# Attention block with a sparse query choice: the maximum search issues differences three tiles ahead, and keeps all heads' means and maxima

## The diff under test

TensorE now issues the difference of tile t+3 ahead of the base of tile t, across heads too, and waits for a head's keys where its first difference is issued. The means and maxima of all 16 heads have columns of their own (SMX, SMN), and the subtraction and the negation are made once per batch for all heads, after the last maximum. The banks (two sets for differences, two for bases) and the four SC buffers stay as they are.

```diff
--- before.py
+++ after.py
@@ -188,8 +188,8 @@
         KS = [a.take([2056], BF16) for _ in range(2)]
         QS1 = [a.take([L], BF16) for _ in range(2)]
         SC = a.take([4, HALF])
-        SMX = a.take([2, NT])
-        SMN = a.take([2, NT])
+        SMX = a.take([H, NT])
+        SMN = a.take([H, NT])
         a = Area(work)
         K2S = [a.take([L], BF16) for _ in range(2)]
         SK = a.take([2, NT, TERMS + 6], BF16)
@@ -619,7 +619,7 @@
                                 act.wait_ge(max_done, b * (H * NT) + i * 32 + (par * NT + t + 1))
                                 s.activation(SC[:, t % 4], PS[:, 2 * (n % 2):2 * (n % 2) + 2].rearrange("p a n -> p (a n)"), ACT.Relu).then_inc(relu_done, 1)
                             else:
-                                s.activation(SMN[:, par], PS[:, 2 * (n % 2), 0:NT], ACT.Identity).then_inc(relu_done, 1)
+                                s.activation(SMN[:, bass.ds(i * 2 + par, 1)].rearrange("p o t -> p (o t)"), PS[:, 2 * (n % 2), 0:NT], ACT.Identity).then_inc(relu_done, 1)
                             n += 1
 
                 def take_queries(i, par, n):
@@ -930,37 +930,23 @@
                 dve.wait_ge(kbar_out, 32 * (b + 1))
                 for k in range(5):
                     dve.wait_ge(parts_out[k], 64 * (b + 1))
-                n0 = vs.base + vs.n
                 def row_maximum(i, par, t):
                     n = par * NT + t
                     dve.wait_ge(base_ready, b * (H * NT) + i * 32 + (n + 1 + 2 * NT))
                     dve.wait_ge(relu_done, b * (H * 17) + i * 34 + (n + par + 3))
                     dve.sem_inc(vector_held, 1)
                     v.tensor_tensor_reduce(SC[:, t % 4], PS[:, 4 + 2 * (t % 2):6 + 2 * (t % 2)].rearrange("p a n -> p (a n)"), SC[:, t % 4], 1.0, -3.0e38,
-                                           ALU.add, ALU.max, SMX[:, par, t:t + 1]).then_inc(max_done, 1)
-
-                def sparsity(i, n):
-
-                    dve.wait_ge(relu_done, b * (H * 17) + i * 34 + (n * 17 + 19))
-                    dve.wait_ge(max_done, b * (H * NT) + i * 32 + ((n + 1) * NT + 4))
-                    h = i * 2 + n
-                    v.tensor_tensor(spars[:, :, bass.ds(h, 1)].rearrange("p t o -> p (t o)"), SMX[:, n % 2], SMN[:, n % 2], ALU.subtract)
-                    v.tensor_scalar(negmax[:, :, bass.ds(h, 1)].rearrange("p t o -> p (t o)"), SMX[:, n % 2], -1.0, None, ALU.mult).then_inc(vstep, 1)
-                    dve.wait_ge(vstep, i * 2 + (n0 + n + 1))
-
-                def dve_pair(i, first):
-                    for par in range(2):
-                        for t in range(NT):
-                            row_maximum(i, par, t)
-
-                            if t == 1 and not (first and par == 0):
-                                sparsity(i, par - 1)
-
-                dve_pair(0, True)
-                with dve.Fori(1, PAIRS) as i:
-                    dve_pair(i, False)
-                sparsity(PAIRS - 1, 1)
-                vs = Count(n0 + H)
+                                           ALU.add, ALU.max, SMX[:, i * 2 + par, t:t + 1]).then_inc(max_done, 1)
+
+                for h in range(H):
+                    for t in range(NT):
+                        row_maximum(h // 2, h % 2, t)
+
+                dve.wait_ge(relu_done, (b + 1) * (H * 17) + 2)
+                dve.wait_ge(max_done, (b + 1) * (H * NT) + 4)
+                v.tensor_scalar(negmax[:].rearrange("p t h -> p h t"), SMX, -1.0, None, ALU.mult)
+                v.tensor_tensor(spars[:].rearrange("p t h -> p h t"), SMX, SMN, ALU.subtract).then_inc(vstep, 1)
+                dve.wait_ge(vstep, vs.next())
 
 
                 spf = spars[:].rearrange("p t h -> p (t h)")
@@ -1320,7 +1306,9 @@
                 def differences(i, par, t):
 
                     n = par * (NT + 1) + t
-
+                    par %= 2
+                    if t == 0:
+                        pe.wait_ge(kq_in[par], b * (PAIRS * 144) + i * 144 + (144 if n < 34 else 288))
                     pe.wait_ge(relu_done, b * (H * 17) + i * 34 + (n + 1))
                     if t < NT:
                         for k in range(2):
@@ -1337,13 +1325,25 @@
                         last = mm(PS[:, 4 + 2 * (t % 2) + k], QS1[par][0:TERMS, t * P:(t + 1) * P], KS[par][0:TERMS, K1 + k * 512:K1 + (k + 1) * 512], start=True, stop=True)
                     last.then_inc(base_ready, 1)
 
-                with pe.Fori(0, PAIRS) as i:
-                    for par in range(2):
-                        pe.wait_ge(kq_in[par], b * (PAIRS * 144) + i * 144 + 144)
-                        differences(i, par, 0)
-                        for t in range(NT):
-                            differences(i, par, t + 1)
-                            first_half(i, par, t)
+                AHEAD = 3
+
+                def pe_maxima(i, par, last):
+                    for t in range(2, AHEAD):
+                        differences(i, par, t)
+                    for t in range(NT):
+                        if t + AHEAD <= NT:
+                            differences(i, par, t + AHEAD)
+                        elif not last:
+                            differences(i, par + 1, t + AHEAD - NT - 1)
+                        first_half(i, par, t)
+
+                differences(0, 0, 0)
+                differences(0, 0, 1)
+                with pe.Fori(0, PAIRS - 1) as i:
+                    for par in range(2):
+                        pe_maxima(i, par, False)
+                pe_maxima(PAIRS - 1, 0, False)
+                pe_maxima(PAIRS - 1, 1, True)
 
 
                 pe.wait_ge(sp_ready, b + 1)
```

## What the kernel has to compute

```python
q = _split_heads(x @ Wq + bq)
k = _split_heads(x @ Wk + bk)
scores = jnp.einsum('bhqd,bhkd->bhqk', q, k) * scale
sparsity = scores.max(axis=-1) - scores.mean(axis=-1)
_, top_idx = jax.lax.top_k(sparsity, U)
```

## Baseline

| what | value |
|---|---|
| time, median of 3 runs | 1975.32 us (1974.8 to 1975.72) |
| profiled execution | 1980.49 us, span 1978.8 us |
| busy share of the span | PE 79%, DVE 65%, ACT 49%, POOL 13% |
| L939 (row maximum) on the chain that ended last | 15% of the span |
| first batch's search, first and last start of L939 | 156.16 and 459.31 us |
| second batch's search, first and last start of L939 | 1125.77 and 1432.19 us |
| granted TensorE clock, 172 to 456 us | 1.00 of full speed |

### Its profile

The page is one execution under the profiler, slowest core; times in us unless marked ns, Lnnn a source line. Parts: engine busy times, 40 slices in busy tenths (PEclk is TensorE's granted clock), DMA queues, the critical chain, the costliest instruction groups (busy, mean ns, idle before and its releaser), DMA issues.

```text
span 1978.8 us, 31306 instructions
## 1 busy us (share of the span) xinstructions
PE 1558.1 (79%) x8016; PEld 853.4 (43%) x8018; DVE 1286.3 (65%) x3281; ACT 975.8 (49%) x1276; POOL 250.6 (13%) x270
## 2 busy tenths in 40 slices
PE   2768888883489759899988688888817995789989
PEld 1442222221244334588865322222204543348878
DVE  3768999998566476422228699999976656652211
ACT  2217888882265433332531288888704562333333
POOL 0330000001033300110003200000012441011100
PEclk7888999997699879899899799999958997889989
DMA  8231111110011120044012211111001112003410
GB/s 258 101 97 41 39 44 35 48 32 16 6 45 41 35 81 0 22 147 148 22 38 96 80 43 37 46 34 48 16 16 29 47 42 89 0 0 122 157 48 32
DMA packets 85363, 112.65 MB, mean 57 GB/s; under 512 B 21090, under 2 KB 70978, under 8 KB 84804
## 3 DMA queue, kind: packets, MB, share of 16 engines
q1 hardware_dynamic: 82244, 111.44, 18.6%
q0 software_dynamic: 3072, 0.66, 0.3%
HBM read 87.25 MB, written 24.78 MB: 57 GB/s over the span
## 4 chain that ended last, share of the span: by engine, by line
PE 45%; DVE 27%; issue 15%; ACT 5%; DMA 3%; DVEq 2%; SPq 1%; POOL 0%; ACTq 0%; PEld 0%; PEldq 0%; POOLq 0%
DVE work_area L939 15%; PE psum L1524 6%; PE psum L1571 6%; PE psum L1385 4%; PE psum L1397 3%; PE psum L1494 3%; PE psum L1532 3%; PE psum L1408 3%; PE psum L1337 3%; PE psum L1546 3%; PE psum L1298 2%; PE psum L1327 2%; DVE work_area L982 2%; PE psum L1310 2%; ACT work_area L620 2%
## 5 line engine op out<-in xcount | busy, mean ns | idle before, releaser
L939 DVE CUSTOM_DVE_ANT_0 work_area<-psum,work_area 128x1024 f32<-128x1024 f32 x512 | 592.4, 1221 | 46.6 <-ACT work_area L620 33.3
L620 ACT ACTIVATE work_area<-psum 128x1024 f32<-128x1024 f32 x512 | 510.4, 1025 | 160.2 <-PE psum L1327 82.0
L1337 PE MATMUL psum<-work_area 96*128 96x512 bf16 x1024 | 311.5, 386 | 65.8 <-DVE work_area L939 27.7
L1327 PE MATMUL psum<-work_area 96*128 96x512 bf16 x1024 | 303.8, 384 | 37.9 <-DMA work_area<-q_parts 27.9
L636 ACT ACTIVATE work_area<-psum 128x614 f32<-128x614 f32 x256 | 164.0, 681 | 109.8 <-PE psum L1397 108.9
L1337 PEld LDWEIGHTS psum<-work_area 96*128 96x128 bf16 x1024 | 64.3, 98 | 286.4 <-DVE work_area L939 272.4
L1327 PEld LDWEIGHTS psum<-work_area 96*128 96x128 bf16 x1024 | 92.4, 98 | 178.1 <-ACT work_area L620 46.2
L1524 PE MATMUL psum<-xn,work_area 128*128 128x257 f32 x512 | 118.2, 390 | 6.3 <-ACT work_area L691 6.3
L1397 PE MATMUL psum<-work_area 99*128 99x307 bf16 x512 | 100.6, 303 | 23.6 <-ACT work_area L628 12.2
L1494 PE MATMUL psum<-slots_T,work_area 128*128 128x512 f32 x256 | 118.8, 609 | 0.1
L1571 PE MATMUL psum<-expert_out,work_area 128*128 128x256 f32 x512 | 117.6, 384 | 0.0
(11 more groups left out here) (230 smaller groups left out, 1981.3 us busy)
## 6 DMA issues: line engine op xcount, KB each, us to landing
work_area<-in_L_ffn_w_dram SPq DMA_DIRECT2D x32, 1024.0 KB, 5.1
work_area<-q_parts SPq DMA_DIRECT2D x192, 64.0 KB
k_parts<-work_area SPq DMA_DIRECT2D x24, 384.0 KB, 3.2
work_area<-k_parts SPq DMA_DIRECT2D x32, 192.8 KB
q_parts<-work_area SPq DMA_DIRECT2D x16, 384.0 KB, 2.6
work_area<-k_parts SPq DMA_DIRECT2D x32, 192.0 KB
work_area<-k_parts SPq DMA_DIRECT2D x32, 128.5 KB
x_res<-in_L_attn_x_dram SPq DMA_DIRECT2D x2, 2048.0 KB, 11.9
```

The source lines that it names most:

```text
L620: s.activation(SC[:, t % 4], PS[:, 2 * (n % 2):2 * (n % 2) + 2].rearrange("p a n -> p (a n)"), ACT.Relu).then_inc(relu_done, 1)
L939: v.tensor_tensor_reduce(SC[:, t % 4], PS[:, 4 + 2 * (t % 2):6 + 2 * (t % 2)].rearrange("p a n -> p (a n)"), SC[:, t % 4], 1.0, -3.0e38, A ...
L1327: last = mm(PS[:, 2 * (n % 2) + k], QS1[par][0:TERMS, t * P:(t + 1) * P], KS[par][0:TERMS, k * 512:(k + 1) * 512], start=True, stop=True)
L1337: last = mm(PS[:, 4 + 2 * (t % 2) + k], QS1[par][0:TERMS, t * P:(t + 1) * P], KS[par][0:TERMS, K1 + k * 512:K1 + (k + 1) * 512], start=Tru ...
```

## Forecast, written ahead of the run

VectorE paces the maximum search at 1.145 us a tile; the change's three-tile loop would make it 1.19. Terms +24 (loop), +10 (mean's turn), +3 (batch starts), -26 (old losses) give about +11 us: 1987 us, range 1968 to 2002.

## Measured

Change in run time: +0.97%.

The changed kernel took 1995.38 us (median, 1991.76 to 1997.58) against 1975.52 us for the kernel before in the same comparison: ratio 1.0097, interval 1.0086 to 1.0109, so 19.9 us slower. The forecast was 1987 us.

The account below looks back on a forecast made before the run.

Parts of the forecast that it names:

- the loop that was forecast: Maximum search: copy, difference, base and maximum close a ring over three tiles, 3.58 us or 1.19 a tile, adding 24 us.
- the hand-over to VectorE: Maximum search, from the end of the base's two products on TensorE to the maximum: about 0.15 us of the 3.58.
- the two other hand-overs: Maximum search: 0.14 us after a maximum's 1.15 us until its end is known, and about 0.06 us after ScalarE's copy.
- head's end: At each head the mean's turn in the two difference banks adds some 0.3 us, 10 us in all.
- What the change gives back: Losses of the old order in both batches' maximum searches, at heads and pair ends: some 26 us to be recovered.
- The small subtraction and its wait: At each head in the old order, 0.36 us idle and the two operations on VectorE; the change removes this loss.
- The late copies at the head ends: At pair ends in the old order a late copy costs time; the change means to remove it, no separate size given.
- the edges of each batch: At each batch's start the first base waits for two copies: about 1.5 us twice, 3 us in the sum.
- The other side: Maximum search: shorter hand-overs keep the round under 3.43 us, VectorE runs without gaps, about 1952 us; faster given 0.2.

## Review

### Why the prediction was right

The time rose by 17 to 20 us where 11 had been forecast, and the loop that was forecast is what slowed the kernel. How near the sum came is in part luck: one term erred the other way from the rest.

**The main cause is a loop over three tiles, closed by the new order of TensorE.** With the difference of tile t+3 ahead of the base of tile t, the base waits until ScalarE's copy of tile t+1 has emptied the difference banks, and that copy waits for VectorE's maximum of tile t-3 to free one of four buffers. The round took 3.60 us in the trace after: 1.27 us from the start of a maximum to the copy that it lets go, 1.03 us copy, 0.04 to the difference, 0.45 from it to the base, 0.59 for the base's products, 0.22 to VectorE. That makes 1.20 us a tile where VectorE alone needs 1.144. The forecast had 3.58 us and 1.19; in it the hand-over to VectorE was 0.07 us too short and the two other hand-overs 0.02 us too long each. With six copy buffers and everything else as changed the kernel took 1956.2 us, and with a lead of two tiles 1955.1 us; either lets the same latency span four tiles, 0.90 us a tile, and VectorE is the limit again. The new order put alone into the kernel before made it 35.9 us slower (2007.4 against 1971.5 us).

**Loop and head's end together: about right.** A head of 16 tiles takes 19.42 us after the change, 1.11 us over VectorE's own 16 x 1.144 = 18.31 us. Over 32 heads that is 36 us; the forecast had 24 for the loop and 10 for the mean, which takes a seventeenth turn in the difference banks at each head's end. Where the loop does not bind, with a lead of two tiles, a head takes 18.52 us. By that comparison, if the head's end costs the same with both leads, the loop is worth 29 us and the head's end 7.

**What the change gives back: 26 us forecast.** The heads before stood 0.95 us over 18.31, 30 us in all. The estimate of 26 came from a first search taken to end at 460.5 us and to last 304.4 us (304.3 by its own figures), and it ended at 463.97. With the right end the forecast's sum would have been some 4 us lower, further from the result. Two things were to be given back. The small subtraction and its wait went from the heads, 0.62 us each: with the subtraction made once per batch and a lead of one tile, the searches shortened by 19.4 us (613.0 to 593.6) and the time by 16.3 us (1955.1 against 1971.5); the large subtraction costs 0.8 us a batch, which the sum had left out. The late copies at the head ends, which the early crossing was meant to remove, mostly stayed: with a lead of two the searches were only 1.1 us shorter still (592.5), less than its later first maxima cost, 1.4 us a batch. Measured against VectorE's own pace, 36 lost against 30 no longer lost leaves 5 to 6, and the slow first head of each batch adds nearly 2, which makes up the 7.3 us by which the searches grew.

**The step that was mis-sized: the edges of each batch.** The forecast had 1.5 us twice for a later first maximum. Measured were 2.3 us twice, because four differences stand ahead of the first base, two of them behind copies, and the granted clock there is the lower of its two levels, 0.50 of full speed from 152 to 158.5 us (a pair of products takes 1.06 us, and 0.59 later); 0.8 us twice for the large subtraction; and nearly 2 us in the slow first heads. Searches 7.3, starts 4.6, end 1.6: 13.5 us, against 8 to 15 between executions at equal granted clock.

**What no term covered:** 3 to 8 us of the medians, in executions with a lower granted TensorE clock. Neither where they arise nor a link to the change is shown.

**The other side,** a time near 1952 us if the loop stayed under 3.43 us, did not come; the kernels without the binding loop show how far it was, 1955 to 1956 us. The loop missed VectorE's pace by only 0.17 us in 3.43.

The Trainium skill, "Perfetto Trace Analysis", section "Optimization Strategy", says that one gap repeating along a stretch, on the engine that should be saturated, can mean too few buffers. The traces here agree: in the middle of a head 0.15 us is lost at every third maximum with four buffers, and nothing with six.

### What to carry to other kernels

Before an operation is issued further ahead, write down the ring that it closes: what it waits for, what that waits for, back to the engine that should be busy, with the durations of the trace and the number of tiles spanned. Here, with a lead of k tiles and a buffer last used n tiles back, the ring spans n - k + 2 tiles, where the 2 are the two sets of difference banks (n = 4 and k = 3: three tiles). So one more tile of lead takes one tile out of the ring, and lead and buffers have to grow together. When a change has two halves, run each alone: here one gained 16 us and the other lost 36, and the lead was not needed at all, since one tile ahead with the subtraction made once took 1955.1 us. And read a pace from the distances between starts: the idle column showed only 8 us more idle time before the maxima (54.6 against 46.6), and the steps showed the pattern.

### What the runs showed of the hardware

Neighbouring maxima overlap in the trace: each is recorded with 1.22 us, and the next starts 1.15 us after it. So a step of 1.30 us leaves only 0.08 us between two records, and the timeline names no releaser for it. The hand-over from the end of TensorE's products to VectorE took 0.22 us (204.04 to 204.26), and 0.28 us with the new order alone; that from ScalarE's end to TensorE took 0.04 us (202.96 to 203.00). Ten executions of one unchanged kernel ranged from 1970.8 to 1981.4 us while the mean granted clock went from 0.914 to 0.908: a time difference under 10 us has to be read beside the clocks.
